# A graph kernel with two layers: messages issued two half tiles ahead, source one-hots made on ScalarE, other phase limits

**Trace summary.** How to read it: one execution, slowest core, us unless ns; L and a number is a source line. 1 busy time by engine, 2 the same in 40 slices (tenths; PEclk the granted TensorE clock), 3 DMA queues, 4 the chain that set the end, 5 groups by cost and what they waited for, 6 DMA issues and landing times.

```text
span 1740.3 us, 23327 instructions
## 1 busy us (share of the span) xinstructions
PE 1646.3 (95%) x7947; PEld 1336.8 (77%) x7947; DVE 1147.2 (66%) x2055; ACT 565.1 (32%) x943; POOL 690.3 (40%) x641
## 2 busy tenths in 40 slices
PE   8789999999999999997999999899899999999997
PEld 7667888888877777775778787777777878888886
DVE  4644555555536777775878787387787867556486
ACT  3211111111113333333656555355555542111100
POOL 1000277777740000003777675377777633000000
PEclk9988999999999999998999999999999999999999
DMA  6220344244332122125777774667767484334643
GB/s 233 76 79 31 115 123 138 71 140 117 79 96 85 37 86 91 37 85 189 248 242 208 228 232 130 225 194 243 232 207 244 134 296 142 137 135 160 269 159 109
DMA packets 111207, 264.56 MB, mean 152 GB/s; under 512 B 20422, under 2 KB 20662, under 8 KB 110960
## 3 DMA queue, kind: packets, MB, share of 16 engines
q0 software_dynamic: 38256, 104.17, 21.2%
q1 hardware_dynamic: 38880, 87.69, 14.7%
q10 hardware_dynamic: 33952, 71.20, 10.8%
HBM read 199.49 MB, written 77.86 MB: 159 GB/s over the span
## 4 chain that ended last, share of the span: by engine, by line
PE 74%; DMA 7%; DVE 6%; issue 6%; POOL 3%; ACT 2%; DVEq 1%; ACTq 0%; POOLq 0%; SPq 0%
PE PG L693 48%; PE PG L838 6%; PE PG L812 5%; PE PG L903 5%; DMA RAW<-y,REC 3%; PE PM L704 3%; PE PM L715 2%; PE PM L716 2%; PE PM L750 1%; DMA WORK<-y,REC 1%; POOL XLO L642 1%; POOL records L580 1%; DVEq L1372 1%; DMA EDGE_ROWS<-edge_rows 1%; ACT STAGE L953 1%
## 5 line engine op out<-in xcount | busy, mean ns | idle before, releaser
L693 PE MATMUL PG<-WHI,XHI 128*128 128x512 f32 x1600 | 646.6, 404 | 2.5 <-DVE WLO L1153 2.5
L693 PE MATMUL PG<-WLO,XHI 128*128 128x512 f32 x1600 | 634.7, 397 | 0.0
L693 PE MATMUL PG<-WHI,XLO 128*128 128x512 f32 x1600 | 633.3, 396 | 0.0
L693 PEld LDWEIGHTS PG<-WHI,XHI 128*128 128x128 f32 x1600 | 307.7, 192 | 68.9 <-issue 2.4
L693 PEld LDWEIGHTS PG<-WHI,XLO 128*128 128x128 f32 x1600 | 307.1, 192 | 66.3
L693 PEld LDWEIGHTS PG<-WLO,XHI 128*128 128x128 f32 x1600 | 307.8, 192 | 62.3
L1153 DVE TENSOR_TENSOR WLO<-WRAW,WHI 128x512 fp32r<-128x512 f32 x176 | 121.1, 693 | 234.8 <-ACT WHI L946 232.4
L953 ACT ACTIVATE STAGE<-PG 128x512 f32<-128x512 f32 x200 | 118.5, 592 | 453.1 <-PE PG L693 452.9
L619 POOL DMA_INDIRECT WORK<-y,REC x184 | 204.7, 1112 | 84.4 <-issue 45.8
L580 POOL DMA_INDIRECT records<-RREC,IDX x160 | 211.3, 1321 | 61.0 <-issue 43.7
L619 POOL DMA_INDIRECT RAW<-y,REC x184 | 207.0, 1125 | 67.0 <-issue 42.1
(11 more groups left out here) (255 smaller groups left out, 2281.5 us busy)
## 6 DMA issues: line engine op xcount, KB each, us to landing
y<-STAGE ACTq DMA_DIRECT2D x200, 256.0 KB, 2.7
WRAW<-in_L_gnn_weight_dram SPq DMA_DIRECT2D x30, 1024.0 KB, 8.6
EDGE_ROWS<-edge_rows POOLq DMA_DIRECT2D x10, 1000.0 KB, 6.4
WORK<-y SPq DMA_DIRECT2D x15, 512.0 KB, 3.7
WRAW<-in_L_gnn_w_gate_dram SPq DMA_DIRECT2D x6, 1024.0 KB, 11.6
WORK<-x SPq DMA_DIRECT2D x10, 512.0 KB, 4.8
WORK<-in_x_dram SPq DMA_DIRECT2D x9, 512.0 KB, 3.6
XROWS<-in_x_dram SPq DMA_DIRECT2D x9, 512.0 KB
```

Source lines behind the costliest of these rows:

```text
L693: last = pe.matmul(PG[:, bank, :], lhs[:, k, t * P:(t + 1) * P], rhs[:, j % 2, k, :], start=(k == 0 and n == 0), stop=(k == KT - 1 and n = ...
```

**Starting point.**

| | us |
|---|---|
| median of 3 runs | 1737.99 (1737.6 to 1747.56) |
| the profiled execution, its own time | 1742.12 |
| its span (first to last instruction) | 1740.3 |
| granted TensorE clock, mean | 0.974 |

**Computes.**

```python
# layer 0: relational graph convolution with a gate
out = x @ root + bias
for r in range(8):
    mask = (edge_type == r)
    sums = segment_sum(x[src] * mask[:, None], dst)
    cnt = segment_sum(mask, dst)
    out = out + (sums / maximum(cnt, 1.0)[:, None]) @ weight[r]
z = concatenate([out, x], axis=1) @ w_gate + b_gate
x = layernorm(x + tanh(out) * z + x * (1.0 - z))
# layer 1: GCN with self loops and symmetric norm
deg = segment_sum(1, dst_with_loops); dinv = rsqrt(deg)
h = x @ W
x = layernorm(x + relu(segment_sum(h[src] * norm[:, None], dst) + b))
```

**Modification.**

- The counts take steps 151 to 215 (65 instead of 77), run 0 takes steps 227 to 312 (86 instead of 77), run 1 takes 324 to 396. `count_setup` comes at 148 instead of 149, `start_sums(0)` at 218 instead of 233.
- In both runs ScalarE and DVE issue the messages of TensorE's step s + 2 at their step s, and now behind that step's evacuation and `w_low_next`.
- Source one-hots move from DVE to ScalarE: the distance of each column number from the source (Abs), then 1 minus it cut at 0 (Relu). Two pairs are made at the start, and each later one behind the counts of the pair two before.
- The lane one-hots of `look_up` are 128 columns wide instead of 125; the three extra are zero.
- In the sort DVE does `sort_step` ahead of `x_low` and `w_low_next`.
- A new semaphore lets POOL's gathers start when the gather buffers are cleared (run 0) or the row numbers moved (run 1), instead of when `start_sums` is done. Four of the eight buffers are cleared before `count_out` is waited for.

```diff
-SETUP_STEP = 149
-COUNT_FROM, COUNT_TO = 153, 230
-RUN0_FROM, RUN0_TO = 236, 313
-RUN1_FROM, RUN1_TO = 323, 397
+SETUP_STEP = 148
+COUNT_FROM, COUNT_TO = 151, 216
+RUN0_FROM, RUN0_TO = 227, 313
+RUN1_FROM, RUN1_TO = 324, 397
-SUMS0_STEP, SUMS1_STEP = 233, 321
+SUMS0_STEP, SUMS1_STEP = 218, 321
+LEAD = 2
...
+def ahead(pairs):
+    return {s - LEAD: these for s, these in pairs.items()}
...
-        LANEHOT = place("LANEHOT", [P, CHUNK, EPART], F16, "split_lo")
+        LANEHOT = place("LANEHOT", [P, CHUNK, P], F16, "split_lo")
...
-                pool.wait_ge(work_clear, run + 1)
+                pool.wait_ge(rows_free, run + 1)
...
                 pe.wait_ge(hot_ready, pair + 1)
+                pe.wait_ge(src_hot_ready, pair + 1)
...
-                    pe.matmul(PM[0:EPART, 0, e * 2 * NT:(e + 1) * 2 * NT], hot,
+                    pe.matmul(PM[:, 0, e * 2 * NT:(e + 1) * 2 * NT], hot,
...
+            def src_hot(pair):
+                act.wait_ge(cells_done, pair + (AHEAD - 1))
+                for e in range(2):
+                    nc.scalar.activation(SRCFAR[:, e, :], IOTA[:, 0:P], ACT.Abs, bias=SRC_LOC[:, 2 * pair + e:2 * pair + e + 1],
+                                         scale=-1.0).then_inc(src_far, 1)
+                act.wait_ge(src_far, 2 * pair + 2)
+                nc.scalar.activation(SRCHOT[:, 2 * (pair % 2):2 * (pair % 2) + 2, :], SRCFAR[:, :, :], ACT.Relu, bias=ONE[:, 0:1],
+                                     scale=-1.0).then_inc(src_hot_ready, 1)
+                act.wait_ge(src_hot_ready, pair + 1)
...
                 for s in range(start, end):
-                    if run is not None:
-                        for pair in pairs.get(s, ()):
-                            message(pair, run)
                     if s % 2 == 0:
...
+                    for pair in pairs.get(s, ()):
+                        if run is None:
+                            if pair == 0:
+                                act.wait_ge(src_fields, 2)
+                                src_hot(0)
+                                src_hot(1)
                             take_counts(pair, pair)
+                            if pair + 2 < NPAIR:
+                                src_hot(pair + 2)
+                        else:
+                            message(pair, run)
...
-                    V.tensor_scalar(SRCHOT[:, s, :], IOTA[:, 0:P], SRC_LOC[:, tile], None, ALU.is_equal)
...
             for q in range(SORT_TILES):
+                sort_step(q)
                 if q + 2 < NT:
                     x_low(q + 2)
                 w_low_next(q // TILES_BODY, q % TILES_BODY)
-                sort_step(q)
...
+            for row in raw[4:]:
+                V.memset(row, 0.0)
             dve.wait_ge(count_out, 16)
-            for row in raw:
-                V.memset(row, 0.0)
+            for row in raw[:4]:
+                last = V.memset(row, 0.0)
+            last.then_inc(rows_free, 1)
             start_sums(0)
-            steps(SUMS0_STEP, RUN0_FROM)
+            steps(SUMS0_STEP, RUN0_FROM - LEAD)
...
-            steps(RUN0_FROM, SUMS1_STEP, RUN0_PAIRS, lambda pair: message_step(pair, 0))
+            steps(RUN0_FROM - LEAD, SUMS1_STEP, messages=ahead(RUN0_PAIRS), run=0)
```

More of the change, by code:

```diff
@@ L262, in gnn_resnorm_kernel @@
         LANE = small("LANE", [P, 1], F32)
+        ONE = small("ONE", [P, 1], F32)
         IDENT = small("IDENT", [P, P], F32)
@@ L270, in gnn_resnorm_kernel @@
         COLS = place("COLS", [P, NCOL], F16, "early", 8 * ETILES + 4 * ECOL)
+        SRCFAR = place("SRCFAR", [P, 2, P], F16, "early", 8 * ETILES + 4 * ECOL + 2 * NCOL)
         T10 = place("T10", [P, 4, NT], F32, "onehot", 768)
@@ L323, in gnn_resnorm_kernel @@
         hot_ready = sem("hot_ready")
+        src_fields = sem("src_fields")
+        src_far = sem("src_far")
+        src_hot_ready = sem("src_hot_ready")
         cells_done = sem("cells_done")
@@ L331, in gnn_resnorm_kernel @@
         work_clear = sem("work_clear")
+        rows_free = sem("rows_free")
         got = [sem(f"got{b}") for b in range(2 * SLOTS)]
@@ L746, in look_up @@
                     hot = LANEHOT[:, e, :]
-                    pe.matmul(PM[0:EPART, 0, e * 2 * NT:(e + 1) * 2 * NT], hot,
+                    pe.matmul(PM[:, 0, e * 2 * NT:(e + 1) * 2 * NT], hot,
                               START_16[:, e, :, :].rearrange("p a g -> p (a g)"), start=True, stop=True)
                     for part in range(2):
-                        last = pe.matmul(PM[0:EPART, 1 + e // 6, e % 6 * NKEY:(e % 6 + 1) * NKEY], hot, COUNT_16[:, part, :],
+                        last = pe.matmul(PM[:, 1 + e // 6, e % 6 * NKEY:(e % 6 + 1) * NKEY], hot, COUNT_16[:, part, :],
                                          start=(part == 0), stop=(part == 1))
@@ L1003, in steps @@
                         store_y(i, jt)
-                    if run is None:
-                        for pair in pairs.get(s, ()):
+                    for pair in pairs.get(s, ()):
[4 more added lines that the diff above has]
+                                src_hot(1)
                             take_counts(pair, pair)
+                            if pair + 2 < NPAIR:
+                                src_hot(pair + 2)
+                        else:
+                            message(pair, run)
             act.sem_inc(cells_taken, AHEAD)
@@ L1020, in _ @@
                 w_high_next(0, jt)
-            steps(SUBSTEPS, RUN0_FROM, COUNT_PAIRS)
+            steps(SUBSTEPS, RUN0_FROM - LEAD, COUNT_PAIRS)
             act.wait_ge(sorted_in, 16)
-            steps(RUN0_FROM, RUN1_FROM, RUN0_PAIRS, 0)
-            steps(RUN1_FROM, TURN_STEP, RUN1_PAIRS, 1)
+            steps(RUN0_FROM - LEAD, RUN1_FROM - LEAD, ahead(RUN0_PAIRS), 0)
+            steps(RUN1_FROM - LEAD, TURN_STEP, ahead(RUN1_PAIRS), 1)
             def gate_high():
@@ L1266, in chunk_starts @@
                 dve.wait_ge(edge_rows_in, 16 * (c + 1))
-                V.tensor_scalar(LANEHOT[:, :, :], EDGE_ROWS[:, 0, :].rearrange("p (e q) -> p e q", e=CHUNK), LANE[:, 0:1], None,
+                if c == 0:
+                    V.memset(LANEHOT[:, :, EPART:P], 0.0)
+                V.tensor_scalar(LANEHOT[:, :, 0:EPART], EDGE_ROWS[:, 0, :].rearrange("p (e q) -> p e q", e=CHUNK), LANE[:, 0:1], None,
                                 ALU.is_equal).then_inc(lanes_ready, 1)
@@ L1347, in count_setup @@
                 link(V.tensor_scalar(t_grp, REC[:, :, 3], 7, None, ALU.logical_shift_right))
-                V.tensor_copy(SRC_LOC[:, :], t_loc)
+                V.memset(ONE[:, :], 1.0).then_inc(src_fields, 1)
+                V.tensor_copy(SRC_LOC[:, :], t_loc).then_inc(src_fields, 1)
                 t_dst = WORK[:, 2 * ETILES:3 * ETILES].bitcast(I32)
@@ L1416, in message_step, with steps @@
                         msg_add(last, last, run)
-            def steps(start, end, pairs={}, pair_step=None):
+            def steps(start, end, pairs={}, pair_step=None, messages={}, run=None):
                 for s in range(start, end):
@@ L1423, in steps @@
                         w_low_next(s // SUBSTEPS, s % SUBSTEPS // 2 - 1)
+                    for pair in messages.get(s, ()):
+                        message_step(pair, run)
             dve.sem_inc(cells_added, AHEAD)
@@ L1455, in _ @@
             V.tensor_scalar(LARGE[:, :], DEG_MAX[0:1, :], float(EXACT), None, ALU.is_gt).then_inc(large_ready, 1)
-            steps(RUN0_FROM, SUMS1_STEP, RUN0_PAIRS, lambda pair: message_step(pair, 0))
+            steps(RUN0_FROM - LEAD, SUMS1_STEP, messages=ahead(RUN0_PAIRS), run=0)
             dve.wait_ge(agg_out, 16)
-            V.tensor_scalar(REC[:, :, 0], REC[:, :, 0], float(YROWS), None, ALU.add)
+            V.tensor_scalar(REC[:, :, 0], REC[:, :, 0], float(YROWS), None, ALU.add).then_inc(rows_free, 1)
             start_sums(1)
-            steps(SUMS1_STEP, RUN1_FROM)
-            steps(RUN1_FROM, TURN_STEP, RUN1_PAIRS, lambda pair: message_step(pair, 1))
+            steps(SUMS1_STEP, RUN1_FROM - LEAD)
+            steps(RUN1_FROM - LEAD, TURN_STEP, messages=ahead(RUN1_PAIRS), run=1)
             def gate_low():
```

**Estimate beforehand.** TensorE, busy 95% of the span, was the bound, so gains come only from gaps, half-clock stretches or shorter instructions. Terms sum to -60 us: 1742.1 to 1682, less 4.1 for the median, 1678 us; range 1664 to 1692.

**Outcome.** The edit saved 3.7% of the run time.

The changed kernel takes **1677.3 us** (median of 8 runs, 1675.5 to 1679.5; before 1740.3). The ratio is 0.9634, 95% interval 0.9619 to 0.965: 3.7% faster, inside the forecast's own range. Its profiled execution took 1680.1 us, with a span of 1678.1.

What follows compares the result with a forecast made beforehand.

Steps and rivals of the forecast that it cites:

- Sort step first, -33: Histograms, 54 to 144 us: DVE's earlier copy removes TensorE's waits and half clock, -33 us; bounds 0 and -34.
- rival 3: Histogram stretch: the x split comes late and half of the first gain goes, 1694 us; chance 0.07.
- Lane one-hots, -12.5: Ten look-ups in the sort: 128-column weight loads take less time, -12.5 us; bounds 0 and -14.
- Rival 2: Look-ups keep their price despite the wider one-hots, 1690 us; chance 0.08.
- Start of counts, +0.7: First count: edges and counts both come 5.4 us earlier, so the wait before it stays, +0.7 us.
- ScalarE, +3: Count stretch: source one-hots on ScalarE at 1.2 us a pair cause small TensorE waits, +3 us; bounds -3 and +10.
- Rivals 6 and 7: ScalarE reloads tables at function changes, 1755 or 1991 us, chance 0.03; ScalarE bounds the counts, 1720 us, chance 0.04.
- Wait at 220, -1: Behind the counts: a new TensorE wait, some 11 us, against 14 us lost at 236 vanishing, -1 us; bounds -4, +1.
- Rival 4: Half tile 220: no wait there, if something hides start_sums after all, 1664 us; chance 0.05.
- Run 0, -14: First message run: with 86 half tiles TensorE becomes the bound, 5 of 19 us lost remain, -14 us; bounds 0, -19.
- Rival 1: First message run still bound by gathers or bursts, the 19 us stay, 1692 us; chance 0.11.
- Run 1, -3: Second message run: POOL's gathers still set the pace, -3 us for its short waits on DVE; bounds -7 and +4.

Runs made afterwards that it cites:

- the plain loads: Every second gather of the second message run replaced by a plain load, on top of the changed kernel with SUMS0_STEP 220 (result wrong): 1635.7 us, ratio 0.9399.

**Why the prediction was right, and where it was off.**

The total came within 1 us, but partly because its misses cancel: the gain was 63 us and not 60, from a median before that came out 2.3 us higher (1740.3) than the three runs the forecast started from, and the terms below miss by up to 5 us either way.

- **Sort step first, -33:** -34.7 by half tiles. The x split was never late, so rival 3 falls. Undone alone, the order costs 42 us, because it also brings the edges some 6 us sooner to the first count.
- **Lane one-hots, -12.5:** -11.7, and 11.6 when undone. Rival 2 falls. The estimate from the nearest row (histogram loads, 128 columns) was the right one to take.
- **Start of counts, +0.7:** -1.7. I let 5.4 us cancel 5.4; the order was worth 6.1.
- **ScalarE, +3:** +3.3, in part by luck. The price, 1.19 us of busy time a pair, is the 1.2 assumed, and ScalarE was busy 194 of 241 us in the counts (199 of 240 forecast). But with the one-hots on DVE 1.7 of the 3.3 us stay (4.6 us left, 2.9 before), so ScalarE's part in these half tiles is 1.6. And the wait was not for ScalarE's one-hots, as I had it, but for DVE's, which ScalarE's late high parts held up. Rivals 6 and 7 fall: one table load, and an engine with room. This window shows it, all engines of the changed kernel:

```profile
459.00:700.00 241.00, 232.95 (x1147) 173.41 (x1146) 166.85 (x313) 194.32 (x421) 0.00 (x0) 0.99 0.17 62
```

- **Wait at 220, -1: the step that failed.** The place, the releaser (L1182) and the reason were forecast, and TensorE came 11.5 us after the last count (10.9 forecast). The path was 25.9 us and not 20.7 to 22.8. I shortened the old path by the four fills that left it, and did not ask what the fills had been covering: the bias row, which then set the end. That alone gives 22.9 us; the other 3.0 are its later landing, which I had not asked about either. The stretch changed by +2.5. Rival 4 falls.
- **Run 0, -14:** -19.2. The mechanism was right, the size too careful: with TensorE as the bound nothing was left of the bursts, where I had left 5 us. Rival 1 falls. I had named the lead beside the 86 half tiles; the runs give the half tiles nearly all of it. What I did not see is that the new order alone would have cost 86 us (1766.8 without the lead in the new order, 1680.8 in the old), and that the lead's job is to pay for that.
- **Run 1, -3, and the end, 0:** -1.5 and +2.3. In the nine kernels here whose run 1 is the same, the two together lose between 31 and 37 us, and the kernel before 36: neither number can be told from none. That POOL sets the pace there is shown by the plain loads. Rival 5 falls with 1 to 3.

**What to carry over.**

When a cost leaves the path, look for what ran under its cover before you subtract it. A split, copy or evacuation queued behind a long wait on its engine is worth checking for its due time: one half tile's weight split, moved ahead of one stop, gave 17 us. And where two streams meet, work out which of them has less time in the stretch: giving TensorE nine half tiles more to do while POOL gathers removed 19 us of gaps without making anything faster.

**What was unexpected of the hardware.**

- Activations with few columns: 0.391 us for 128 columns (Abs, f16) and 0.509 for 256 (Relu), beside 0.706 for 640 and 1.061 for 1024 of other functions in the earlier trace rows. The line through the two long forms gave 0.23 for 128, so the part that doesn't shrink with the columns is larger than the line has it. The Trainium skill ("ScalarE: Activation LUTs", What ACT_TABLE_LOAD costs) gives an activation whose bias is a column of 128 values about 280 ns and 0.833 ns an element. By that the estimate is 387 and 493 ns, and the trace agrees within 16 ns.
- The 256 KB bias row landed 3.6 us after its issue before, and after 6.2 to 7.6 us in every kernel that had issued 2 MB of weights ahead of it, gathers beside it (6.6) or not (7.0).
- A gather takes POOL 1.00 to 1.09 us for the eight issued ahead of run 0 and 1.14 on average within run 1. Most of that is not the compares; what it is stays open.
